# The ratings' one-hot of a recommender kernel, made on VectorE in place of ScalarE

### Which function is being tuned?

```python
e = item_emb[uv_adjacency]            # [4096, 64, 128]
r = rating_emb[ratings]               # ratings in 0..4
p = user_emb[nodes]
x = relu(concatenate([e, r], -1) @ w1 + b1)
x = relu(x @ w2 + b2)
a = relu(concatenate([x, broadcast(p)], -1) @ wa1 + ba1)
a = relu(a @ wa2 + ba2)
logits = (a @ wa3 + ba3)[..., 0]
return einsum('nk,nkd->nd', softmax(logits), x)
```

### Which lines change?

The one-hot is made by one VectorE compare of the raw ratings with a column of rating numbers, which the set-up puts in a free column of the PSUM bank `ps_m`. The two ScalarE ACTIVATEs, their buffer and their semaphore go. VectorE makes it in the same rounds, after `a_lo` and the small work of the round. TensorE writes to the bank that the compare reads, so it gets three new waits for `s_onehot`: ahead of the output transpose in round 11, of the denominators in round 7, and of the user transpose in round 12.

```diff
--- before.py
+++ after.py
-        apart = sb("apart", [P, TILE])
...
-        ps_den = ps_m[:, P:P + 1]
+        ps_den, ps_rating = ps_m[:, P:P + 1], ps_m[:, P + 1:P + 2]
...
@@ ScalarE @@
-            def make_onehot(g, q):
-
-                act.wait_ge(s_rate, (g + 1) * 16 * QT)
-                nc.scalar.activation(apart[:], rate_raw[:, q, :], ACT.Abs, scale=-1.0,
-                                     bias=cst[:, C_RATING:C_RATING + 1]).then_inc(s_apart, 1)
-                act.wait_ge(s_apart, g * GQ + q + 1)
-                nc.scalar.activation(onehot[:, q % 2, :], apart[:], ACT.Relu, scale=-1.0,
-                                     bias=cst[:, C_ONE:C_ONE + 1]).then_inc(s_onehot, 1)
-
-            make_onehot(0, 0)
...
-                    if r in R_ONEHOTS:
-                        q = (R_ONEHOTS.index(r) + 1) % GQ
-                        if q and group_live(g, 0):
-                            make_onehot(g, q)
-                        if not q and group_live(g, 0) and group_live(g, -1):
-                            make_onehot(g + 1, q)
...
@@ VectorE @@
+            step(nc.vector.tensor_copy(ps_rating, cst[:, C_RATING:C_RATING + 1]))
...
+            def make_onehot(g, q):
+
+                dve.wait_ge(s_rate, (g + 1) * 16 * QT)
+                nc.vector.tensor_tensor(
+                    onehot[:, q % 2, :], rate_raw[:, q, :],
+                    ps_rating.broadcast_to([P, TILE]), ALU.is_equal
+                ).then_inc(s_onehot, 1)
...
             user_join(0, 1)
+            make_onehot(0, 0)
...
                     if r == R_PX and has_next:
                         user_split(g + 1)
+                    if r in R_ONEHOTS:
+                        q = (R_ONEHOTS.index(r) + 1) % GQ
+                        if q and group_live(g, 0):
+                            make_onehot(g, q)
+                        if not q and has_next:
+                            make_onehot(g + 1, q)
...
@@ TensorE @@
                     if r == R_OUT and group_live(g, 1):
                         pe.wait_ge(s_sum, done(g, r, LAG_SUM + 1))
                         if group_live(g, 0):
+                            pe.wait_ge(s_onehot, g * GQ + 4)
                             pe.wait_ge(s_utc, g + 1)
...
                     if r == R_DEN_T and group_live(g, 1):
                         pe.wait_ge(s_den_w, g)
+                        if group_live(g, 0):
+                            pe.wait_ge(s_onehot, g * GQ + 3)
                         nc.tensor.matmul(ps_den, den_w[:].rearrange("p k q n -> p (k q n)"),
...
                         pe.wait_ge(s_ux, g + 1)
+                        pe.wait_ge(s_onehot, g * GQ + 4)
                         transpose_user(g + 1)
```

More of the change, by code:

```diff
@@ L212, in build_program @@
         s_a1_lo, s_mul, s_sum = sem("s_a1_lo"), sem("s_mul"), sem("s_sum")
-        s_apart, s_onehot = sem("s_apart"), sem("s_onehot")
+        s_onehot = sem("s_onehot")
         s_ut, s_utc, s_uw = sem("s_ut"), sem("s_utc"), sem("s_uw")
```

### What did one profiled run look like?

One profiled execution on the slowest core, in us unless ns is written; L12 is line 12 of the kernel. 1 busy time (PEld: TensorE's weight loads), 2 busy tenths in 40 slices (PEclk: granted clock), 3 DMA queues, 4 the chain that ended last, 5 costly groups with the idle time before them and its releaser, 6 DMA issues.

```text
span 2544.0 us, 54823 instructions
## 1 busy us (share of the span) xinstructions
PE 2413.5 (95%) x9987; PEld 1493.7 (59%) x9987; DVE 2035.4 (80%) x3508; ACT 1580.9 (62%) x2658; POOL 1891.5 (74%) x2006
## 2 busy tenths in 40 slices
PE   4999999999999999999999999999999999999997
PEld 3666566566565665656556565665656556565654
DVE  3788788788787887878788778887888888788887
ACT  2666666666666665666566666666666666666664
POOL 7777777777777777777777777777777777777773
PEclk9999999999999999999999999999999999999999
DMA  4333323222222222222222222222222222222220
GB/s 98 61 63 62 62 58 63 63 62 61 57 62 62 62 62 61 57 62 62 62 61 57 62 62 62 61 61 58 62 62 62 61 57 62 62 62 61 60 58 25
DMA packets 123046, 155.36 MB, mean 61 GB/s; under 512 B 70183, under 2 KB 85486, under 8 KB 122638
## 3 DMA queue, kind: packets, MB, share of 16 engines
q0 software_dynamic: 64064, 131.33, 21.8%
q1 hardware_dynamic: 48718, 18.99, 4.5%
q10 hardware_dynamic: 9984, 2.58, 0.7%
HBM read 150.61 MB, written 2.10 MB: 60 GB/s over the span
## 4 chain that ended last, share of the span: by engine, by line
PE 34%; POOL 29%; issue 15%; ACTq 9%; DVE 7%; DMA 3%; ACT 2%; SPq 0%; POOLq 0%; DVEq 0%
POOL gathered L436 29%; PE ps_l L981 7%; PE ps_a L1013 6%; PE ps_l L900 5%; PE ps_a L900 5%; ACTq L520 4%; ACTq L247 3%; PE ps_t L964 3%; DMA gathered<-in_item_emb,idx 3%; PE ps_a L1015 2%; PE ps_l L983 2%; ACTq L517 2%; PE ps_bc L1031 1%; DVE expo_w L724 1%; DVE e L714 1%
## 5 line engine op out<-in xcount | busy, mean ns | idle before, releaser
L436 POOL DMA_INDIRECT gathered<-in_item_emb,idx x2001 | 1890.3, 945 | 611.5 <-issue 602.2
L730 DVE SCALAR_TENSOR_TENSOR x_lo<-ps_l,x_hi 128x512 fp32r<-128x512 f32 x511 | 350.6, 686 | 380.2 <-ACT x_hi L537 375.9
L537 ACT ACTIVATE x_hi<-ps_l 128x512 fp32r<-128x512 f32 x511 | 300.5, 588 | 494.4 <-issue 345.0
L981 PE MATMUL ps_l<-e,w_f 128*128 128x512 f32 x1022 | 536.7, 607 | 57.2 <-DVE x_lo L730 57.0
L1013 PE MATMUL ps_a<-x,wa_f 128*128 128x512 f32 x1018 | 519.8, 592 | 0.0
L745 DVE SCALAR_TENSOR_TENSOR a_lo<-ps_a,a_hi 128x512 fp32r<-128x512 f32 x509 | 349.2, 686 | 75.8 <-ACT a_hi L549 70.9
L983 PE MATMUL ps_l<-onehot,rating_st 128*128 128x512 f32 x511 | 406.0, 795 | 0.0
L1015 PE MATMUL ps_a<-ind,user_st 128*128 128x512 f32 x509 | 405.0, 796 | 0.0
L543 ACT ACTIVATE x<-ps_l,b_col 128x512 f32<-128x512 f32 x510 | 348.8, 684 | 85.9 <-issue 75.6
L557 ACT ACTIVATE a<-ps_a,ba_col 128x512 f32<-128x512 f32 x508 | 350.2, 689 | 31.1 <-PE ps_a L900 6.0
L714 DVE COPY e<-ps_t 128x512 f32<-128x512 f32 x512 | 349.2, 682 | 12.1 <-PE ps_t L964 8.3
(11 more groups left out here) (107 smaller groups left out, 2747.4 us busy)
## 6 DMA issues: line engine op xcount, KB each, us to landing
user_rows<-in_user_emb SPq DMA_DIRECT2D x3968, 0.5 KB
gathered_x<-in_item_emb ACTq DMA_DIRECT2D x3968, 0.5 KB
gathered<-in_item_emb,idx POOLq DMA_INDIRECT x2001
gathered_pair<-in_item_emb ACTq DMA_DIRECT2D x1024, 0.5 KB
gathered_pair<-in_item_emb SPq DMA_DIRECT2D x1024, 0.5 KB
rate_raw<-in_ratings SPq DMA_DIRECT2D x128, 80.0 KB
idx<-in_edge_idx SPq DMA_DIRECT2D x128, 8.0 KB
x<-in_node_of_edge SPq DMA_DIRECT2D x1, 2048.0 KB, 14.5
```

The costliest lines, as they stand in the source:

```text
L436: return nc.gpsimd.indirect_dma_start(out=dst, out_offset=None, in_=table, in_offset=bass.IndirectOffsetOnAxis(ap=index, axis=0))
L730: nc.vector.scalar_tensor_tensor(x1_lo[:, k, :], ps_l1[:], 0.0, x1_hi[:, k, :], ALU.max, ALU.subtract).then_inc(s_x1_lo, 1)
L981: nc.tensor.matmul(ps_l1[:], w1_f[:, 0, :], e[:, t % 2, :], start=True, stop=False)
```

### How fast was the old version?

| | us |
|---|---|
| median of 3 runs | 2546.12 (2545.47 to 2546.14) |
| the profiled execution's own time | 2545.9 |
| its span in the profile | 2544.0 |
| TensorE matmul (PE) busy | 2413.5 (95%) |
| VectorE (DVE) busy | 2035.4 (80%) |
| ScalarE (ACT) busy, DMA issues not counted | 1580.9 (62%) |
| GpSimd (POOL) busy | 1891.5 (74%) |
| gathers of GpSimd, L436: 2001 of 945 ns each | 1890.3 |
| granted TensorE clock | 0.998 |

### Did it help?

The edit cost 0.79% of the run time.

The changed kernel takes 2565.89 us (median of 6 runs, 2564.25 to 2567.08); the kernel before, run beside it on the same chip, 2545.62 us (6 runs). The ratio is 1.0079, with a 95% interval of 1.0066 to 1.0092: about 20 us slower.

A forecast was written before the change was run, and what follows sets the result against it. GpSimd's gathers and TensorE were taken to run nearly level; 0.87 us of delay less 0.6 of room left at most 8 us over 31 groups, half returned, about +3 us: 2549 us, range 2543 to 2558.

The forecast's parts named there:

- the transpose 0.87 us later per group: TensorE's output transpose in round 11 would wait for VectorE's compare, starting near 1242.65 instead of 1241.78 in each group.
- this leaves about 0.25 us per group: TensorE's delay of 0.87 us per group, set against 0.6 us of room; 8 us over 31 groups at most.
- should return half: Of at most 8 us lost on TensorE, the last group and the faster x_hi would give half back.
- 0.6 us of room: TensorE's slack per group: it waited 14.1 us for gathers in 1800 us, about 23 groups.
- the 8 us: Upper bound of TensorE's loss from the new round 11 wait: about 0.25 us per group over 31 groups.
- the sum has 3: The forecast's total for the whole kernel, about +3 us, after half of the loss is returned.
- the lighter ScalarE stream: 1.45 us less ScalarE per four tiles, counted as nothing; rival: shorter x_lo waits outweigh the new wait, about 2540 us; faster: 0.09.
- GpSimd never pauses: GpSimd's 2001 gathers, 1.247 us each with the fixed 0.3 us, fill 2495 of 2544 us, untouched by the change.
- the other two new waits: TensorE's new one-hot waits other than round 11's were said to be long satisfied, so they cost nothing.

### Why was the prediction wrong?

The forecast was 2549 us, from 2543 to 2558, within 0.2% being likeliest; the measured 2565.89 lies above the range.

- **The main cause was named and nearly rightly sized: once per group TensorE now waits, ahead of the output transpose, for VectorE's compare, and this makes it slower than the gathers.** The forecast had the transpose 0.87 us later per group. The trace shows 0.95 us of waiting (21.9 us in 23 times), and 1.03 us of TensorE's time in the one round that was compared piece by piece. With this transpose and its wait moved behind the round's first-layer matmuls, and all else kept, the kernel took 2544.84 us beside 2545.43 for the kernel before: the full 20 us come back. With the wait alone put into the kernel before, where the one-hot comes later and the wait is 1.8 us, it took 2589.23 us.
- **The step that failed: "this leaves about 0.25 us per group", and "should return half".** The forecast set the 0.87 us against 0.6 us of room, the time that TensorE had spent waiting for gathers in each group, and counted the rest of the change as nothing. The measured drift is (1734.42 - 1717.40) / 22 = 0.77 us per group. It is a small difference of near-equal numbers: 0.87 less 0.6 of room gave 0.27, while 1.03 for the wait, plus 0.3 for the rest of the change, less 0.6, gives 0.73. The errors of 0.16 and 0.3 us are small against a round of about 5 us, but they nearly tripled the remainder.
- **What the 0.3 us is, stays open.** With the transpose moved, and all of VectorE's new work kept, TensorE's waits for gathers fell from 14.1 to 7.3 us in the same 1800 us (23 groups), so 0.3 us per group of its room was used; its waits on VectorE's weighted tile rose from 7.8 to 11.6 us, which points to VectorE's load. Two other runs put that load lower. With the one-hot compare on VectorE reading its column from SBUF, and no new waits, TensorE needed 77.56 us per group outside its waits for gathers, against 77.47 before: 0.09 more. With the wait alone added to the kernel before, and no work moved, TensorE lost 2.13 us per group for a named wait of 1.8: there 0.3 us came with the wait itself.
- **Nothing was returned on the way.** The lag behind the kernel before grew steadily to 20.6 us at the 30th of 32 output transposes; only the end gave 2.2 us of it back (18.4 at the last). Halving the sum for this had no row behind it, and half of the 8 us would have been 4, where the sum has 3.
- **Right, to within a few us: the lighter ScalarE stream gained TensorE nothing.** It did 153 us less work, and its idle time before `x_hi` (its part of the first layer's output) grew from 494 to 647 us: it finished sooner and waited longer. TensorE's waits on `x_lo`, VectorE's part, which is made from it, fell only from 41.7 to 38.7 us in 22 groups.
- **Right: GpSimd's pace was untouched, and TensorE's room of 0.6 us per group was real.** The wait for gathers, 13.1 us in 22 groups, was used up whole. But "GpSimd never pauses" was as true after the change, with TensorE by then the slower engine. Its last gather starts at 2505 us in both kernels; TensorE's last output transpose comes 36 us after it before and 54 us after it now.
- **Right: the other two new waits cost nothing.** TensorE shows no wait for the one-hot ahead of the denominators or the user transpose.

### What carries over to other kernels?

Where two engines run level, work out the slack of each as the wait it really has per iteration, and set all added delays against it without rounding any to zero: once the slack is gone, each further tenth of a microsecond counts in every iteration. An operand parked in a PSUM bank that TensorE also writes brings waits along, and these belong where TensorE has other work ahead of them; with this one moved behind the first-layer matmuls of its round, the kernel took 2544.84 us in place of 2565.89, no more than before the change. A producer with a deep ring looks busy and unhindered after it has ceased to be the limit (here with the consumer up to 20 us late), so ask the consumer whether it still waits.

### What did the runs show of the hardware?

- A VectorE compare of 128x512 with its one-column operand in SBUF took 684 ns in the median, hardly more than with the column in PSUM (677 ns). Its price is on GpSimd: an indirect gather that started 0.04 to 0.52 us after it took up to 1.47 us in place of 0.94, and a running one was not held up. The gathers together took 19 us more over 128 compares, 0.15 us each; reckoned as the compare's full length each time it would have been 88.
- The two forms of the compare cost nearly the same by different causes: with the column in SBUF and no new waits the kernel took 2564.09 us and the gathers were slower; with the column in PSUM it took 2565.89 and TensorE was stalled.
- GpSimd, filling a ring of 32 gathers (40 us), showed no longer pause while TensorE fell 20.6 us behind. With TensorE further behind, in the kernel before with the wait added, the first pause came at a lag of about 26 us.
